# Moving a gated (GRU) node update from a pass of its own into the edge loop that feeds it

## The edit

`edge_stage1` and `node_stage1` become one `layer1_stage`. The edge products go to three banks, in thirds of three, three and two steps, and are added by VectorE in three slices instead of two. The scattered products rotate over two banks, so that the last third of a group shares the bank of its first third. The two banks that this frees hold the gate products of one tile pair; the pair's chain is spread over the slots of the edge loop from slot 22 on, one pair in four slots, with single buffers, and each pair is normalised and stored at once. Layer 0 stores the transpose of `x1` that it makes anyway, so that layer 1 loads it instead of turning `x1`. The sums over the gates enter as an f32 row pair (`augT`, 2 rows) in place of 12 rows of bfloat16 parts. ScalarE loads the sigmoid and tanh tables once in four slots and then the ones of the edge work again. `node_stage1` and the splitting of rows into bfloat16 parts are removed whole.

```diff
                         sp.wait_ge(x1_made, i + 1)
                         sp.sem_inc(sp_go, 1)
                         store_rows(i, s.x1, x1, x1_out)
+                    i = pair_at(q, o, 13)
+                    if i is not None:
+                        sp.wait_ge(x1T_evac, i + 1)
+                        sp.sem_inc(sp_go, 1)
+                        tiles = two_tiles(mybir.EngineType.SP, i)
+                        for t in range(2):
+                            there = s.x1T[bass.ds(tiles[t] * P, P), :]
+                            sp.dma_start(there, x1T[:, t, :]).then_inc(x1T_out, 16)
                     i = pair_at(q, o, 15)
                     if i is not None:
...
         efT_ps = ps("efT_ps", [P, G // 2, P], F32)
-        pre = ps("pre1", [P, 4, 2, 256], F32)
-        out = ps("scattered1", [P, 3, 512], F32)
+        pre = ps("pre1", [P, 3, 512], F32)
+        out = ps("scattered1", [P, 2, 512], F32)
+        bank_n, bank_rz = ps("bank_n", [P, 512], F32), ps("bank_rz", [P, 2, 2 * D], F32)
+        T_ps, s_ps = bank_n[:, 0:2 * P], bank_n[0:1, 2 * P:4 * P]
+        n_ps = bank_n.rearrange("p (t a d) -> p t a d", t=2, a=2)
...
+                        i = pair_at(q, o, BEHIND + 1)
+                        if i is not None:
+                            tiles = two_tiles(mybir.EngineType.SP, i)
+                            if later(i, 1):
+                                sp.wait_ge(n_made, i)
+                                sp.sem_inc(sp_go, 1)
+                            for t in range(2):
+                                sp.dma_start(xT[:, t, :], s.x1T[bass.ds(tiles[t] * P, P), :]).then_inc(xT_in, 16)
+                        i = pair_at(q, o, BEHIND + 2)
+                        if i is not None:
+                            tiles = two_tiles(mybir.EngineType.SP, i)
+                            if later(i, 1):
+                                sp.wait_ge(part_made, i * 2)
+                                sp.sem_inc(sp_go, 1)
+                            for t in range(2):
+                                last_one = isinstance(i, int) and i == PAIRS - 1 and t == 1
+                                rows = slice(0, LASTROWS if last_one else P)
+                                sp.dma_start(x[rows, t, :], rows_of(s.x1, tiles[t], last_one)).then_inc(x_in, 16)
...
-                        pool.wait_ge(pre_used, (o - 1) * (2 * R) + 2 * q + 2)
+                        pool.wait_ge(pre_used, (o - 1) * (3 * R) + 3 * q + 3)
...
                         tiles = load_values(nc, mybir.EngineType.PE, tile_of[0:1, bass.ds((g - 1) * G, G)], TILES - 1)
                         pe.wait_ge(efT_made, g)
                         pe.wait_ge(hotT_made, g)
-                        for half in range(2):
+                        for third, (first, end) in enumerate(THIRDS):
                             if used(g, 2):
-                                pe.wait_ge(pre_used, g * 2 + half - 3)
-                            for k in range(4 * half, 4 * half + 4):
-                                nc.tensor.matmul(pre[:, k // 2, k % 2, 0:W], efT[par][:, k // 2, :],
+                                pe.wait_ge(pre_used, g * 3 + third - 5)
+                            for k in range(first, end):
+                                bank, at = slot[k]
+                                nc.tensor.matmul(pre[:, bank, at:at + W], efT[par][:, k // 2, :],
                                                  w1e2[:, k % 2, :], start=True, stop=False)
-                                last = nc.tensor.matmul(pre[:, k // 2, k % 2, 0:D], hotT[par][:, k * P:(k + 1) * P],
+                                last = nc.tensor.matmul(pre[:, bank, at:at + D], hotT[par][:, k * P:(k + 1) * P],
                                                         s.near[:, bass.ds(tiles[k], 1), :], start=False, stop=True)
...
                             if k % 4 == 0:
                                 pe.wait_ge(hotw_made, g * 2 - 5 + k // 4)
                                 pe.wait_ge(z_made, g * 2 - 5 + k // 4)
-                            bank, at = slot[k]
-                            if used(g, 4) and at == 0:
-
-                                pe.wait_ge(added, (g - 4) * G + min(k + 3, G) + 1)
+                            third, at = slot[k]
+                            bank = (q + 1 + third) % 2
+                            if third == 2 and at == 0:
+                                pe.wait_ge(added, (g - 3) * G + THIRDS[0][1] + 1)
+                            elif used(g, 4) and at == 0:
+                                pe.wait_ge(added, (g - 4) * G + THIRDS[third + 1][1] + 1)
                             last = nc.tensor.matmul(out[:, bank, at:at + W], hotw[par][:, k, :], z[par][:, k, :],
                                                     start=True, stop=True)
                             if k in (2, 5, 7):
                                 last.then_inc(scattered, 1)
-                loop_groups(pe, steps, 3)
+                def nodes(g, q, o):
+                    i = pair_at(q, o, BEHIND)
+                    if i is not None:
+                        pe.wait_ge(sums_made, i + 1)
+                        if later(i, 1):
+                            pe.wait_ge(t2_made, i)
+                        for t in range(2):
+                            nc.tensor.transpose(T_ps[:, t * P:(t + 1) * P], sums[:, t, 0:D], s.ident_f[:, :])
+                            last = nc.tensor.transpose(s_ps[:, t * P:(t + 1) * P], sums[:, t, D:W], s.ident_f[:, :])
+                        last.then_inc(T_made, 1)
+                    i = pair_at(q, o, BEHIND + 2)
+                    if i is not None:
+                        pe.wait_ge(T_evac, i * 2 + 2)
+                        pe.wait_ge(xT_in, i * 32 + 32)
+                        if later(i, 1):
+                            pe.wait_ge(gates, i)
+                        for t in range(2):
+                            ends = augT[:, t * P:(t + 1) * P]
+                            nc.tensor.matmul(bank_rz[:, t, :], T[:, t, :], wfold[:, 0:2 * D], start=True, stop=False)
+                            nc.tensor.matmul(bank_rz[:, t, :], xT[:, t, :], whh[:, 0:2 * D], start=False, stop=False)
+                            last = nc.tensor.matmul(bank_rz[:, t, :], ends, aug_w[:, 0:2 * D], start=False, stop=True)
+                        last.then_inc(rz_made, 1)
+                        for t in range(2):
+                            ends = augT[:, t * P:(t + 1) * P]
+                            for side, rows, weight in ((0, T[:, t, :], wfold), (1, xT[:, t, :], whh)):
+                                nc.tensor.matmul(n_ps[:, t, side, :], rows, weight[:, 2 * D:3 * D],
+                                                 start=True, stop=False)
+                                last = nc.tensor.matmul(n_ps[:, t, side, :], ends,
+                                                        aug_w[:, (2 + side) * D:(3 + side) * D], start=False, stop=True)
+                        last.then_inc(n_made, 1)
+                loop_slots(pe, steps, nodes, LAST)
             @block.scalar
...
+                def nodes(g, q, o):
+                    i = pair_at(q, o, BEHIND - 1)
+                    if i is not None:
+                        tiles = two_tiles(mybir.EngineType.Activation, i)
+                        act.wait_ge(added, min(g - 3, GROUPS) * G + 1 if isinstance(g, int) else g * G - 3 * G + 1)
+                        if later(i, 1):
+                            act.wait_ge(T_made, i)
+                        act.sem_inc(act_go, 1)
+                        for t in range(2):
+                            last = nc.scalar.copy(sums[:, t:t + 1, :], acc[:, bass.ds(tiles[t], 1), :])
...
+                    i = pair_at(q, o, BEHIND + 7)
+                    if i is not None:
+                        act.wait_ge(t2_made, i + 1)
+                        if later(i, 1):
+                            act.wait_ge(mixed_up, i)
+                        act.sem_inc(act_go, 1)
+                        nc.scalar.activation(new[:, :, :], t2[:, :, :], ACT.Tanh).then_inc(new_made, 1)
+                    j = pair_at(q, o, BEHIND + 3)
+                    if j is not None:
+                        act.wait_ge(rz_made, j + 1)
+                        if later(j, 1):
+                            act.wait_ge(part_made, j * 2)
+                            act.wait_ge(t1_made, j)
+                        act.sem_inc(act_go, 1)
+                        nc.scalar.activation(rz[:, :, :], bank_rz[:, :, :], ACT.Sigmoid).then_inc(gates, 1)
+                    if i is not None or j is not None:
+                        act.preload_act_table_set("natural_log_exp_and_others")
+                loop_slots(act, steps, nodes, LAST)
...
-                        for half in range(2):
-                            dve.wait_ge(pre_made, g * 2 + half - 1)
-                            cut = slice(4 * half, 4 * half + 4)
-                            dve.tensor_tensor(h[other][:, cut, :],
```

(156 more changed lines are left out.)

285 lines of the change are left out of this document (49 added, 236 removed).

## What the kernel has to compute

```python
def _L1_gnn_ref(node_features, edge_indices, edge_features, W1, b1, ln_g, ln_b, W2, b2, gate_w, gate_b, W_ih, b_ih, W_hh, b_hh):
    src, dst = (edge_indices[0], edge_indices[1])
    edge_inputs = jnp.concatenate([node_features[src], node_features[dst], edge_features], axis=1)
    h = edge_inputs @ W1 + b1
    ...
    messages = h @ W2 + b2
    gate = jax.nn.sigmoid(edge_features @ gate_w + gate_b)
    messages = messages * gate
    agg = jax.ops.segment_sum(messages, dst, num_segments=node_features.shape[0])
    gi = agg @ W_ih.T + b_ih
    gh = node_features @ W_hh.T + b_hh
    ...
    r = jax.nn.sigmoid(i_r + h_r)
    z = jax.nn.sigmoid(i_z + h_z)
    n = jnp.tanh(i_n + r * h_n)
    return (1.0 - z) * n + z * node_features
x = _layernorm(x + _L0_gnn_ref(x, edge_index, ...), axis=-1)
x = _layernorm(x + _L1_gnn_ref(x, edge_index, edge_attr_64, ...), axis=-1)
```

## Where the time went without the edit

| | |
|---|---|
| median of 3 runs | 5214.76 us (5188.27 to 5243.74) |
| profiled execution, its own time | 5213.39 us |
| its span | 5211.6 us |
| busy share: TensorE, VectorE, ScalarE, GpSimd | 67%, 77%, 43%, 67% |
| mean granted TensorE clock | 0.808 |

### Profiler output for the unedited kernel

How to read it: one execution, slowest core, us unless ns; L and a number is a source line. 1 busy time by engine, 2 the same in 40 slices (tenths; PEclk the granted TensorE clock), 3 DMA queues, 4 the chain that set the end, 5 groups by cost and what they waited for, 6 DMA issues and landing times. The chain is left out here.

```text
span 5211.6 us, 106603 instructions
## 1 busy us (share of the span) xinstructions
PE 3473.9 (67%) x20538; PEld 3111.5 (60%) x20539; DVE 4009.9 (77%) x15613; ACT 2243.9 (43%) x6325; POOL 3339.5 (64%) x3474
## 2 busy tenths in 40 slices
PE   6642666666666666666557767677777776777797
PEld 5531555555556555655546766667777666667564
DVE  6996677777777777777758888888888888888655
ACT  1210333333333333333336555555555555555323
POOL 0002777777777777777757777777777777777210
PEclk9655677887777777777869888988888888988898
DMA  2112445555554555555534444444444444444102
GB/s 87 54 29 76 135 134 140 143 143 142 141 142 141 143 143 142 142 139 144 144 86 103 101 102 100 102 100 104 100 103 100 102 100 103 102 103 102 38 23 61
DMA packets 626599, 565.15 MB, mean 108 GB/s; under 512 B 375069, under 2 KB 492208, under 8 KB 626264
## 3 DMA queue, kind: packets, MB, share of 16 engines
q0 software_dynamic: 133952, 329.07, 23.7%
q1 hardware_dynamic: 492568, 235.20, 17.6%
HBM read 531.82 MB, written 38.38 MB: 109 GB/s over the span
## 5 line engine op out<-in xcount | busy, mean ns | idle before, releaser
L1658 POOL DMA_INDIRECT crows<-c,cols x1664 | 1659.9, 998 | 513.2 <-issue 469.8
L1214 POOL DMA_INDIRECT bxrows<-bx,cols x1664 | 1615.9, 971 | 508.6 <-issue 506.8
L1259 PE MATMUL scattered<-bxrows,hotw 128*128 128x129 f32 x3328 | 715.5, 388 | 642.2 <-DVE hotw L1420 641.4
L1259 PEld LDWEIGHTS scattered<-bxrows,hotw 128*128 128x128 f32 x3328 | 629.2, 282 | 718.3 <-DVE acc L1417 631.7
L1714 PE MATMUL scattered<-z,hotw 128*128 128x129 f32 x3328 | 618.0, 360 | 547.4 <-DVE hotw L1832 547.4
L1714 PEld LDWEIGHTS scattered<-z,hotw 128*128 128x128 f32 x3328 | 568.0, 262 | 586.2 <-issue 566.4
L1699 PE MATMUL pre<-w1e,efT 128*128 128x129 f32 x3328 | 684.0, 289 | 73.8 <-DVE h L1802 66.4
L1417 DVE TENSOR_TENSOR acc<-acc,scattered 128x129 f32 x1664 | 470.0, 282 | 332.2 <-ACT mask L1330 328.7
L1811 DVE SCALAR_TENSOR_TENSOR z<-h,rstd,ln_g 128x128 f32<-128x128 f32 x1664 | 576.9, 347 | 157.6 <-issue 157.6
L1701 PE MATMUL pre<-near,hotT 128*128 x3328 | 659.5, 281 | 0.0
L1249 PE MATMUL pre<-near,hotT 128*128 x3328 | 543.5, 330 | 151.0 <-DVE h L1396 117.9
(11 more groups left out here) (283 smaller groups left out, 5437.7 us busy)
## 6 DMA issues: line engine op xcount, KB each, us to landing
spread<-place_rows SPq DMA_DIRECT2D x416, 256.0 KB
ef<-in_edge_attr SPq DMA_DIRECT2D x1664, 32.0 KB
bxrows<-bx,cols POOLq DMA_INDIRECT x1664
crows<-c,cols POOLq DMA_INDIRECT x1664
cols<-columns SPq DMA_DIRECT2D x416, 8.0 KB
x_a<-in_x SPq DMA_DIRECT2D x97, 64.0 KB
x_b<-in_x SPq DMA_DIRECT2D x97, 64.0 KB
x<-x_ SPq DMA_DIRECT2D x97, 64.0 KB
```

Of the source, the lines that this page charges most:

```text
L1214: pool.indirect_dma_start(out=bx[q][:, k, 0:2 * D], out_offset=None, in_=s.bx[:, :], in_offset=bass.IndirectOffsetOnAxis(ap=cols[q][:, 0, ...
L1259: last = nc.tensor.matmul(out[:, k // 2, k % 2, 0:W], hotw[v % 2][:, k, :], bx[v][:, k, D:D + W], start=True, stop=True)
L1658: pool.indirect_dma_start(out=crows[q][:, k, 0:D], out_offset=None, in_=s.c[:, :], in_offset=bass.IndirectOffsetOnAxis(ap=cols[q][:, 0, k: ...
```

## A guess before measuring

GpSimd was taken to set the edge part's pace before the change, 10.24 us a group, VectorE close behind. 5213 us less 315 us saved plus 110 us in the loop gave about 5005 us; forecast 4995 us, between 4900 and 5100 us.

## On the chip

Change in run time: +12.3%.

The change made the kernel slower: 5833.25 us median (10 runs, 5826.14 to 5869.65) against 5188.28 us before (10 runs, 5177.4 to 5247.85), a ratio of 1.1226 with a 95% interval of 1.1179 to 1.1273. The profiled execution has a span of 5829.3 us; the mean granted TensorE clock fell from 0.808 to 0.742. (In single profiled executions layer 0 starts at about 479 or at about 515 us, with the same program ahead of it, so lengths inside layer 1 are compared here, not points of time.)

A forecast was written before the change was run, and what follows sets the result against it.

The forecast's parts named there:

- the cost of the gate work in the loop: Edge loop of layer 1: four groups take 44.1 us, 11.0 us a group instead of 10.43 us, 110 us over some 190 groups.
- a stand of VectorE: Slot with the pair's gate products: the next edge products come late and VectorE stands still some 2.3 us.
- VectorE's added work: Edge loop, each pair: seven operations of about 0.42 us or less, statistics and gaps, about 3.5 us; third slice about 0.3 us.
- The end: After the edge loop: the separate pass of about 340 us goes, a 25 us drain of the last pair's chain stays, 315 us saved.
- loses most of its lead: TensorE, edge loop: a scatter's last third waits until VectorE has added the first third in the same slot; no separate size.
- the slot with the gate products: Edge loop, one slot in four: the pair's gate products take about 5 us.
- The other way: Edge loop: VectorE and TensorE take turns in every slot, 2 us a group, 416 us, about 5310 us; slower given 0.05.

## Review

### Why the prediction was wrong

The main cause of the slowdown is the PSUM banks that the gate work was given. Two of the eight banks were taken from the edge work, and the shared banks that result tie TensorE to VectorE: in the changed kernel VectorE waits 3.9 us a group for edge products, and TensorE 2.3 us a group for VectorE's adds. Put into the kernel before, with no gate work in the loop, the rotation of the scattered products over two banks made it 5555 us, against 5197 us with only the edge products in thirds: 358 us. With the gate chain squeezed into one bank, and three banks for the scattered products, the whole change took 5021 us instead of 5833 us, and 5206 us for the kernel before.

**What the prediction had right.** It put the cost of the gate work in the loop at 11.0 us a group instead of 10.43 us, about 110 us. With the banks untied (one gate bank, three scatter banks), a group takes 11.1 us, and the loop costs about 98 us (5021 less 5206 us, and 283 us more for the shorter end: 331 us after the last edge sum before, 48 us in this run). Luck has a part in that: the 11.0 us held 2.3 us a pair for a stand of VectorE, which measured 0.6 us a pair there. VectorE's added work was right: it is busy 9.65 us a group in the changed kernel against 8.74 us, and 0.95 us had been reckoned, gaps included. The end came out at 44 us where 25 us had been put.

**The step that failed.** The prediction said that with two banks TensorE "loses most of its lead", but let VectorE stand still in one slot of four only, 2.3 us, where the gate products lie; the other slots were priced as VectorE's own work and gaps, without a wait. In fact VectorE waits for edge products in every slot: 1.6, 5.3, 1.9 and 7.3 us in four slots in a row, and 15.5 us for four slots on average. The longest waits of the first, second and fourth of these (changed kernel, timeline):

```profile
4010.64 0.56 DVE L1933 TENSOR_TENSOR h<-pre,crows 128x387 f32<-128x387 f32 x1 [1.24 <-PE pre L1736]
...
4027.99 0.56 DVE L1933 TENSOR_TENSOR h<-pre,crows 128x387 f32<-128x387 f32 x1 [4.21 <-PE pre L1736]
...
4058.50 0.56 DVE L1933 TENSOR_TENSOR h<-pre,crows 128x387 f32<-128x387 f32 x1 [6.16 <-PE pre L1736]
```

TensorE has no lead left, so every slot is a closed ring. The last third of a scatter waits for VectorE's adds of the first third (TensorE stands 2.3 us in every slot). Behind it in the queue lie the turned edge features and the next edge products, and VectorE's next slot waits for these. Even a plain slot, without turn or gate products, grew from 10.43 to 12.2 us, and so did the slots of the kernel before when it was given the rotation alone. What was left out are the pieces that a ring lays bare.

One is the load of a group's eight tile numbers into registers. The trace shows it in VectorE's queue, 1.82 us long before and after the change. Before, it starts at 4003.9 us, while VectorE adds until 4005.0 us; in the changed kernel it starts at 4011.6 us, and the last add, which had to wait, ends at 4012.0 us. So less of it is hidden: VectorE's gap before scaling is 1.6 us a group instead of 0.76 us.

The other is the half-speed stretch of TensorE, which moved. In the changed kernel TensorE stands 2.26 us up to 4002.86 us, does the last third and the turned edge features, stands another 0.85 us, and the edge products that follow run at 0.50 of the full clock, the 1.2 GHz level. Before, it stood 2.19 us ahead of the scatter, the scatter ran slow, and the edge products ran at 1.00, the 2.4 GHz level. Stretches of the changed kernel (edge products, then a scatter), then of the kernel before (scatter, then edge products); the columns are start and end, length, busy us (x instructions) of TensorE's matmuls, its weight loads, VectorE, ScalarE and GpSimd, granted clock, DMA share and GB/s:

```profile
4005.30:4009.90 4.60, 4.60 (x21) 4.60 (x22) 3.95 (x14) 4.52 (x6) 0.00 (x0) 0.50 0.02 2
4010.20:4012.80 2.60, 2.60 (x23) 2.44 (x22) 0.99 (x2) 2.47 (x4) 1.16 (x2) 0.99 0.18 50
```

```profile
4001.29:4004.30 3.01, 3.01 (x16) 3.01 (x17) 1.78 (x7) 0.00 (x0) 2.37 (x3) 0.58 0.42 100
4005.20:4008.80 3.60, 3.60 (x34) 3.60 (x32) 3.05 (x12) 3.16 (x19) 2.69 (x4) 1.00 0.37 86
```

At 0.219 us an instruction (4.60 us for 21) instead of 0.106 us (3.60 us for 34), the slow stretch takes TensorE an estimated 2.4 us longer. VectorE's waits for edge products in that slot are 1.24 and 0.33 us, so at most 1.6 us of it shows there as waiting; before, VectorE waited for gathered rows and not for TensorE. In the slot with the gate products, these took 8.3 us, the later ones at 0.50, where about 5 us had been put. What the slow clock costs is worked out from the rows; no run isolated it. The Trainium skill, "TensorE: Matmul & The Clock Gate", section "What's actually happening", says of the clock that "the default state is throttled, and activity releases the throttle"; the 0.50 after a stand and the 0.99 of the busy stretch agree. The fall in the midst of the gate products, shown at the end, does not follow from that sentence.

**The step that was missing.** The turn of a pair's sums writes the bank from which VectorE reads the previous pair's n products, and VectorE reads it at the end of the same slot. This stands in the diff as a wait on `t2_made` and was not priced. TensorE stood 7.3 us there once a pair; the turn moved one slot later brought the kernel from 5833 to 5525 us, 308 us, 6.3 us a pair. The Trainium skill, "PSUM — Partial Sum Buffer", section "PSUM bank collisions raise a hardware error", asks for semaphores "by **bank × quadrant** (by bank is the simple version), not by address"; the waits for the turn and for the shared scatter bank are of that kind, each for the last use of the whole bank, and these runs show the price of such a wait, though no run here shows a collision.

**The sum.** The turn's wait, 308 us, and the rotation inside the change, 504 us (5525 to 5021 us), make the 812 us between the change as it is and the change with untied banks; the kernel before took 5188 to 5206 us beside these runs. The 504 us are more than the rotation's 358 us alone. A likely reason is that without a lead the pair's gate products too fall into the ring, since their slot lasts 18.0 us, but no run shows that by itself: the run with one gate bank also moves phases of the chain, so the 504 us belong to the rotation together with that.

**The other way.** The prediction did name the mechanism by which the time would be lost, turns in every slot at 2 us a group, 416 us and 5310 us in all. With the rotation alone in the kernel before, it measured 1.7 us a group, 358 us, so its size was about right. What was wrong was the weight: slower outcomes got a chance of 0.05 together, without a reason. And 5310 us is still 523 us short, since it has neither the wait at the turn nor the gate products inside the ring. Putting off the last third of the scatter behind the next edge products, with VectorE's adds left where they were, did not help (5715 us at best): VectorE then waited for that third.

### What to carry to other kernels

Before work is moved into a tuned loop, see which buffers it takes, and follow each shared bank round: if engine A waits for B and B's next step waits for what A has queued behind that wait, the slot is the sum of both and no longer the longer of them. Price such a ring with everything in it, also register loads and slow-clock stretches that were hidden before. Here a chain that runs once in four slots could live in one bank, one use after the other, while the third scatter bank, which every slot needs, was worth 358 us in the kernel before, and 504 us here together with the moved phases.

### What the runs showed of the hardware

In the slots shown, of both kernels, TensorE's granted clock falls to the 1.2 GHz level and rises again within the slot, and which products run slow differs. Before, TensorE stood 2.19 us, and the scatter right behind ran at 0.58. After the change it stood 2.26 us, ran at 0.68 for the next 1.59 us, stood 0.85 us, and the edge products ran at 0.50. In the slot with the gate products the clock stayed at 1.00 at first, although TensorE had stood 2.33 us up to 4046.28 us, and fell to 0.50 later, while it was busy without a gap (changed kernel):

```profile
4046.80:4050.10 3.30, 3.30 (x15) 1.87 (x14) 3.30 (x12) 0.16 (x1) 2.38 (x4) 1.00 0.55 127
4051.40:4055.00 3.60, 3.60 (x11) 2.50 (x10) 0.88 (x5) 0.00 (x0) 1.51 (x2) 0.50 0.17 39
```

So the products that run slow are not always those right behind a stand: these ran some 5 us after it.

A load of eight tile numbers into registers took 1.82 us in VectorE's queue and 1.92 us in TensorE's, in the kernel before, in the changed one, and in those with the rotation alone and with one gate bank.
